# Sigmoid of beta made once, and both attention transposes ahead of the scores, in a recurrent-attention kernel on one core

## The edit

The sigmoid of all 16 heads' beta is made once, in 16 partitions, near the start. It is written to a DRAM tensor `sigmoids`, and each turn's 256 values are read from there, spread over 128 partitions, straight into `beta`; the exponential, sum, reciprocal and copy of each turn are gone. At a step's end TensorE transposes `att` of both heads first and then makes the scores that are left; ScalarE reads both transposes ahead of the exponentials of head 0; VectorE runs both `applied_last` back to back, and `attT_rest` ahead of the maxima, save that an odd step keeps the maximum of head 0 in front of them. `sigma` of the next step's first projection moves from the start of a step to the end of the one before. The product with Wo is made in two parts instead of four: one ahead of `update(2)`, one between `pv(1, 0)` and `pv(1, 1)`; none is left behind `update(0)` or behind `apply(3)`.

```diff
@@ -66,6 +66,8 @@
     LW = NW // NHP
     assert LW * NHP == NW and NB % 2 == 0
 
+    sigmoids = nc.dram_tensor("sigmoids", (H, DK), fp32, kind="Internal").ap()
+
     ctx = ExitStack()
     early, attn, late = ExitStack(), ExitStack(), ExitStack()
     with ctx:
@@ -119,11 +121,11 @@
         stats = att_mem[:, 0, :, :].rearrange("p a v -> p (a v)")[:, 0:NT * 6].rearrange("p (n s) -> p n s", s=6)
         mv = att_mem[:, 1, 0, 0:NT * 2].rearrange("p (n s) -> p n s", s=2)
         rstd = att_mem[:, 1, 1, 0:NT]
+        beta_all = att_mem[0:H, 0, 1, :]
         sig_kn = sb("sig_kn", [P, HU, 3, P], fp32, attn)
         mem = sb("mem", [P, HU, BPB, V1], fp32, attn)
         v_first = sb("v_first", [P, HU, BPB, V1], fp32, attn)
         delta1 = sb("delta1", [P, HU, BPB, V1], fp32, attn)
-        beta_raw = sb("beta_raw", [P, HW], fp32, attn)
         beta = sb("beta", [P, HW], fp32, attn)
         beta_1m = sb("beta_1m", [P, HW], fp32, attn)
         wo_hi = sb("wo_hi", [P, RUN, D], f32r, attn)
@@ -164,7 +166,7 @@
         xn_done, xnT_done, xT_hi_done, xT_done = sem("xn_done"), sem("xnT_done"), sem("xT_hi_done"), sem("xT_done")
         w_hi_done, w_lo_done = sem("w_hi_done"), sem("w_lo_done")
         wo_hi_done, wo_lo_done = sem("wo_hi_done"), sem("wo_lo_done")
-        beta_c_done = sem("beta_c_done")
+        betas_in, sigmoids_out = sem("betas_in"), sem("sigmoids_out")
         beta_e_done, beta_d_done, beta_r_done, beta_done = (sem("beta_e_done"), sem("beta_d_done"),
                                                             sem("beta_r_done"), sem("beta_done"))
         proj_done, proj_out = sem("proj_done"), sem("proj_out")
@@ -257,10 +259,13 @@
                     sp.dma_start(w_raw[:, i, :].rearrange("p (c n) -> p c n", c=NC),
                                  w.rearrange("(c p) n -> p c n", p=P)[:, :, bass.ds(n * HW, HW)])\
                       .then_inc(w_loaded[i], 16)
-                sp.dma_start(beta_raw[:, :], betas.rearrange("a h b v -> (a b) (h v)")
+
+            def load_beta(n):
+                sp.dma_start(beta[:, :], sigmoids.rearrange("(a h) v -> a (h v)", a=1)
                              [:, bass.ds(n * HW, HW)].to_broadcast((P, HW))).then_inc(beta_loaded, 16)
 
             load_block(0)
+            sp.dma_start(beta_all[:, :], betas.rearrange("a h b v -> (a b h) v")).then_inc(betas_in, 16)
             load_weights(0)
             for t in range(1, NB):
                 load_block(t)
@@ -283,12 +288,18 @@
                 sp.dma_start(idx_now[:, :], looked[:, bass.ds(n * LW, LW)]).then_inc(idx_now_in, 16)
 
             indices_in(0)
+            sp.wait_ge(beta_r_done, 1)
+            sp.dma_start(sigmoids[:, :], beta_all[:, :]).then_inc(sigmoids_out, 16)
+            sp.wait_ge(sigmoids_out, 16)
+            load_beta(0)
             sp.wait_ge(xnT_done, NB * NC)
             sp.dma_start(wo_raw[:, :, :], Wo.rearrange("(r p) n -> p r n", p=P)).then_inc(wo_loaded, 16)
             with sp.Fori(1, NHP) as n:
                 sp.wait_ge(w_lo_done, n * 3)
+                load_weights(n)
+                sp.wait_ge(vb_done, n * 2 * NB)
                 sp.wait_ge(beta_done, n)
-                load_weights(n)
+                load_beta(n)
                 sp.wait_ge(acc_done, n * (LUT + 1))
                 sp.dma_start(looked_f[:, bass.ds((n - 1) * LW, LW)], w_acc[:, :]).then_inc(looked_out, 16)
                 sp.wait_ge(looked_out, n * 16)
@@ -406,7 +417,7 @@
                     w, par, more = hp * NB + t + 1, (t + 1) % 2, not (last and t == NB - 1)
                     if more:
                         if t == NB - 1:
-                            pool.wait_ge(beta_c_done, hp + 2)
+                            pool.wait_ge(beta_loaded, 16 * hp + 32)
                         first_values(w, par)
                         scaled_values(w, par, 1)
                     if not (last and t == NB - 1):
@@ -431,7 +442,7 @@
                                             wo_hi[:, r:r + 2, :].bitcast(fp32), ALU.subtract).then_inc(wo_lo_done, 1)
 
             pool.wait_ge(zeros_set, 8)
-            pool.wait_ge(beta_c_done, 1)
+            pool.wait_ge(beta_loaded, 16)
             first_values(0, 0, first=True)
             scaled_values(0, 0, 1, first=True)
             scaled_values(0, 0, 2, first=True)
@@ -471,10 +482,6 @@
                 act.wait_ge(w_loaded[i], n * 16 + 16)
                 copy(w_hi[:, i, :], w_raw[:, i, :]).then_inc(w_hi_done, 1)
 
-            def beta_exp(n):
-                act.wait_ge(beta_loaded, n * 16 + 16)
-                nc.scalar.activation(beta_raw[:, :], beta_raw[:, :], ACT.Exp, scale=-1.0).then_inc(beta_e_done, 1)
-
             for i in range(3):
                 split_hi(0, i)
 
@@ -487,6 +494,8 @@
             for f in range(NC):
                 xT_out(f)
             std(slice(TPB, NT))
+            act.wait_ge(betas_in, 16)
+            nc.scalar.activation(beta_all[:, :], beta_all[:, :], ACT.Exp, scale=-1.0).then_inc(beta_e_done, 1)
 
             def fill_out(w, i, first):
 
@@ -640,11 +649,10 @@
                 fill(5)
                 if swap:
                     split_hi(hp + 1, V_)
-                    beta_exp(hp + 1)
                 if front:
-                    softmax_exp(u + 1, 0)
                     attT(0)
                     attT(1)
+                    softmax_exp(u + 1, 0)
                     if front2:
                         fill_out(u + 2, 0, False)
                 else:
@@ -658,7 +666,6 @@
                     for c in range(NC):
                         xT_out((i // 2 + 1) * NC + c)
             softmax_exp(0, 0)
-            beta_exp(0)
             fill_out(1, 0, False)
             copy(spare[:, 3:4], eps_t[:, :]).then_inc(g_done, 2)
             copy(spare[:, 4:5], eps_t[:, :]).then_inc(wo_out, 1)
@@ -716,6 +723,12 @@
             nc.vector.memset(v1[:, :, :, :, DK:V1], 1.0).then_inc(attT_out, 2)
 
 
+            def betas_sigmoid():
+                dve.wait_ge(beta_e_done, 1)
+                nc.vector.tensor_scalar(beta_all[:, :], beta_all[:, :], 1.0, None, ALU.add).then_inc(beta_d_done, 1)
+                dve.wait_ge(beta_d_done, 1)
+                nc.vector.reciprocal(beta_all[:, :], beta_all[:, :]).then_inc(beta_r_done, 1)
+
             def moments(t):
                 dve.wait_ge(x_loaded[t], 16)
                 for n in range(t * TPB, (t + 1) * TPB):
@@ -751,30 +764,10 @@
             inverse(slice(TPB, NT), 1)
             normalise(1)
 
-            def betas_sum(n):
-
-                dve.wait_ge(beta_e_done, n + 1)
-                nc.vector.tensor_scalar(beta_raw[:, :], beta_raw[:, :], 1.0, None, ALU.add).then_inc(beta_d_done, 1)
-
-            def betas_inverse(n, h):
-
-                dve.wait_ge(beta_d_done, n + 1)
-                cols = slice(h * DK, (h + 1) * DK)
-                done = nc.vector.reciprocal(beta_raw[:, cols], beta_raw[:, cols])
-                if h == HU - 1:
-                    done.then_inc(beta_r_done, 1)
-
-            def betas_copied(n, first=False):
-
-                dve.wait_ge(beta_r_done, n + 1)
-                if not first:
-                    dve.wait_ge(vb_done, 2 * NB * n)
-                nc.vector.tensor_copy(beta[:, :], beta_raw[:, :]).then_inc(beta_c_done, 1)
-
             def betas_ready(n):
 
-                dve.wait_ge(beta_c_done, n + 1)
-                nc.vector.tensor_scalar(beta_1m[:, :], beta_raw[:, :], -1.0, 1.0, ALU.mult, ALU.add).then_inc(beta_done, 1)
+                dve.wait_ge(beta_loaded, n * 16 + 16)
+                nc.vector.tensor_scalar(beta_1m[:, :], beta[:, :], -1.0, 1.0, ALU.mult, ALU.add).then_inc(beta_done, 1)
                 dve.wait_ge(beta_done, n + 1)
 
             def sigma(w, par, i, first=False):
@@ -894,8 +887,6 @@
                     if not front:
                         weights_rest(fills)
 
-                if front:
-                    sigma(w, 1 - par, 0)
                 other((0, 1))
                 mem_add(0)
                 if front:
@@ -903,8 +894,6 @@
                 other((2,))
                 applied(1)
                 other((3,))
-                if t == NB - 1 and not last:
-                    betas_copied(hp + 1)
                 pv(0, 0)
                 mem_add(1)
                 if front:
@@ -924,19 +913,16 @@
                     att_sum(h)
                 for h in range(HU):
                     applied_last(h)
+                for h in range(HU):
                     if front and h == (1 if with_wo else 0):
                         softmax_max(w, 0)
+                    attT_rest(h)
+                    if not front:
+                        hidden(0, h)
                 if front:
                     softmax_max(w, 1)
-                betas = t == NB - 2 and not last
-                if betas:
-                    betas_sum(hp + 1)
-                for h in range(HU):
-                    attT_rest(h)
-                    if betas:
-                        betas_inverse(hp + 1, h)
```

(31 more changed lines are left out.)

## The program it belongs to

```python
xn = layernorm(x)
q, k, v = xn @ Wq, xn @ Wk, xn @ Wv          # (8, 256, 16*128) each
beta = sigmoid(betas)                        # (1, 16, 1, 128)
def step(mem, z, qq, kk, vv):                # one segment of 64 rows
    att_dot = softmax(causal(qq @ kk.T / sqrt(128))) @ vv
    sq, sk = elu(qq) + 1, elu(kk) + 1
    att_mem = sq @ mem / (sq @ z)
    delta = vv - sk @ mem / (sk @ z)
    mem, z = mem + sk.T @ delta, z + sum(sk)
    att = beta * att_mem + (1 - beta) * att_dot
    return mem, z, att.reshape(8, 64, 16*128) @ Wo
g = silu(ffn(xn))      # gate, up and down weights are looked up in a table of 16 values
out = x + s * g        # s: the steps' outputs, which a reshape puts in other rows
```

## Baseline

| | |
|---|---|
| median of 3 runs | 926.67 us |
| profiled execution, its own time | 925.57 us |
| its span | 923.8 us |
| PE busy | 870.5 us (94%) |
| DVE busy | 662.8 us (72%) |
| POOL busy | 638.6 us (69%) |
| ACT busy | 558.2 us (60%) |
| chain that ended last | PE 61%, DVE 15%, ACT 11%, issue 9%, POOL 3% |

### One profiled run, no edit

The page is one execution under the profiler, slowest core; times in us unless marked ns, Lnnn a source line. Parts: engine busy times, 40 slices in busy tenths (PEclk is TensorE's granted clock), DMA queues, the critical chain, the costliest instruction groups (busy, mean ns, idle before and its releaser), DMA issues.

```text
span 923.8 us, 19440 instructions
## 1 busy us (share of the span) xinstructions
PE 870.5 (94%) x6130; PEld 793.0 (86%) x6130; DVE 662.8 (72%) x1697; ACT 558.2 (60%) x1290; POOL 638.6 (69%) x463
## 2 busy tenths in 40 slices
PE   4989999999999999999999999999999999889997
PEld 3768989798979898889888888989898988789997
DVE  7887786878677876877687868786778787643323
ACT  4766666667566666766566656675666575633332
POOL 4399959767786777677968597668867799413223
PEclk9999999999999999999999999999999999999999
DMA  7400001000100010001000100001000000000112
GB/s 235 132 1 1 2 23 44 1 0 0 64 1 0 0 64 1 0 0 64 1 0 0 48 17 0 0 10 55 1 0 0 24 1 1 13 24 12 45 45 58
DMA packets 20698, 22.91 MB, mean 25 GB/s; under 512 B 1600, under 2 KB 18336, under 8 KB 20640
## 3 DMA queue, kind: packets, MB, share of 16 engines
q1 hardware_dynamic: 20640, 22.31, 7.8%
HBM read 15.75 MB, written 2.10 MB: 19 GB/s over the span
## 4 chain that ended last, share of the span: by engine, by line
PE 61%; DVE 15%; ACT 11%; issue 9%; POOL 3%; DVEq 0%; DMA 0%; ACTq 0%; POOLq 0%
PE cb L1164 7%; PE pj L998 7%; PE pj L1000 6%; PE pj L999 6%; PE cb L1176 4%; PE sx L999 4%; PE sx L998 4%; PE sx L1000 4%; PE sx L1045 4%; ACT k_raw L458 2%; ACT prob L527 2%; PE tr L1204 2%; DVE delta L854 2%; ACT r_x L517 2%; ACT attT_hi L458 2%
## 5 line engine op out<-in xcount | busy, mean ns | idle before, releaser
L362 POOL TENSOR_SCALAR hit<-idx_now,small 128x544 f32<-128x544 int32 x128 | 284.1, 2220 | 9.4
L367 POOL TENSOR_TENSOR w_acc<-w_acc,hit 128x544 f32<-128x544 f32 x128 | 175.8, 1373 | 13.5 <-POOL hit L362 0.5
L592 ACT ACTIVATE att_mem<-cb,small 64x128 f32<-64x128 f32 x256 | 92.9, 363 | 54.3 <-DVE delta L854 49.7
L998 PE MATMUL pj<-xT_hi,w_hi 128*128 128x512 f32 x256 | 113.1, 442 | 13.1 <-ACT r_x L517 11.3
L376 POOL TENSOR_TENSOR v_first<-v,beta 64x256 f32<-64x256 f32 x64 | 48.9, 765 | 84.3 <-ACT v L458 52.6
L1000 PE MATMUL pj<-xT_hi,w_lo 128*128 128x512 f32 x256 | 101.9, 398 | 0.0
L999 PE MATMUL pj<-xT_lo,w_hi 128*128 128x512 f32 x256 | 101.4, 396 | 0.0
L854 DVE SCALAR_TENSOR_TENSOR delta<-cb,small,vb 64x128 f32<-64x128 f32 x256 | 89.8, 351 | 11.8
L889 DVE TENSOR_TENSOR attT_lo<-tr,attT_hi 128x512 fp32r<-128x512 f32 x64 | 69.6, 1112 | 36.8 <-ACT attT_hi L458 36.8
L527 ACT ACTIVATE prob<-sx,small 128x128 f32<-128x128 f32 x256 | 75.3, 408 | 34.0 <-DVE small L805 34.0
L451 POOL TENSOR_TENSOR hT_lo<-h_f,hT_hi 128x512 fp32r<-128x512 f32 x24 | 32.4, 1353 | 85.2 <-ACT hT_hi L458 85.2
(11 more groups left out here) (146 smaller groups left out, 2585.2 us busy)
## 6 DMA issues: line engine op xcount, KB each, us to landing
idx_now<-looked SPq DMA_DIRECT2D x8, 272.0 KB, 2.4
looked<-w_acc SPq DMA_DIRECT2D x8, 272.0 KB, 2.4
xn<-in_L_attn_x SPq DMA_DIRECT2D x4, 512.0 KB, 8.5
w_raw<-in_L_attn_Wk SPq DMA_DIRECT2D x8, 256.0 KB, 3.2
w_raw<-in_L_attn_Wq SPq DMA_DIRECT2D x8, 256.0 KB, 3.4
w_raw<-in_L_attn_Wv SPq DMA_DIRECT2D x8, 256.0 KB, 3.8
xn<-in_L_attn_Wo SPq DMA_DIRECT2D x1, 2048.0 KB, 9.6
x_in<-in_L_attn_x SPq DMA_DIRECT2D x16, 128.0 KB, 2.6
```

The source lines that it names most:

```text
L362: nc.gpsimd.tensor_scalar(hit[:, k % 2, :], idx_now[:, :], float(k), lut_bc[:, k:k + 1], ALU.is_equal, ALU.mult).then_inc(hit_done, 1)
L367: nc.gpsimd.tensor_tensor(w_acc[:, :], w_acc[:, :], hit[:, k % 2, :], ALU.add).then_inc(acc_done, 1)
L592: done = nc.scalar.activation(att_mem[rows, h, seg - 1, :], cb[h][rows, b * V1:b * V1 + DK], ACT.Copy, scale=r_den[rows, h, b:b + 1])
L998: mm(out_, a_hi, b_hi, start=first, stop=False)
```

## Timing with the edit

Run time went up by 1.4%.

The changed kernel takes 939.88 us (median of 4 runs, 938.97 to 940.42), the kernel before 926.79 us in the same runs. The ratio is 1.0137, with a 95% interval of 1.0119 to 1.0156. The profiled execution has a span of 937.2 us, and TensorE's mean granted clock is 0.995 in it, 0.996 before, so the clock explains about 1 us at most.

The account below looks back on a forecast made before the run. TensorE, busy 94% of the span, was taken to bound the kernel where the change acts. Odd steps +11, even steps +8, inner waits -13 and start -2 gave +4 us: 930 us, between 916 and 940.

Parts of the forecast that it names:

- Odd steps, the new wait at the transposes: End of odd steps, scores no longer covering: TensorE stands about 1.2 us against 0.2 before; net 0.7 us each, 11 us.
- The wait of 0.3 us at the third projection: Odd steps: TensorE's 0.32 us wait goes in exchange for the new one at the transposes of att.
- Odd steps, what is given back: ScalarE and VectorE start odd steps about 1 us earlier, so 0.8 us of inner waits goes in each, 13 us.
- Even steps, the end: Transposes of att, no part of Wo behind the last application: some 0.3 us of new wait in each even step.
- Even steps, the start: Behind update(0), where the part of Wo is gone: even steps meet a wait for delta, 0.6 us each.
- Beta: VectorE's work for beta, such as a 0.94 us reciprocal, goes; worth little in the loop as TensorE was not waiting.
- The 2 us allowed for the start: Gain before step 0, where the first turn's sigmoid stood ahead of it: 2 us allowed.
- The strongest way to the other side: Odd steps win their whole lead and even steps meet no wait for delta: 916 us; chance of faster 0.36.

## Afterwards

### Why the prediction had the direction, and where its steps failed

Slower was forecast, with 4 us, and slower by 13.1 us was measured; 939.88 us lies just under the upper end of the range, 940. The direction is in part luck. Once GpSimd's look-up additions are cut short in both kernels, the new orders, with all the waits that the prediction reasoned with, cost 1.8 us (910.66 against 908.89 us; the runs of the two, 909.45 to 911.0 and 906.87 to 910.21, overlap). The rest comes from a mechanism that it did not have. Below, a turn is four steps, t = 0 to 3; the even ones hold the product with Wo.

**The main cause.** The 13.1 us are lost because, with both new orders together, VectorE's operations with two operands in SBUF (the sums of `att`, `sigma`) meet GpSimd's two-input operations and last until those end, at places where TensorE has nothing left to do in between. The sums of `att` took 670 ns on average, before 503, and the first `sigma` operation behind `sig_k` 744 ns, before 448. With GpSimd's look-up addition cut to 8 of 544 columns in both kernels the changed one took 910.66 us and the one before 908.89 us: 1.8 us apart instead of 13.1. More cover helps as well: with one projection put ahead of the transposes the changed kernel took 929.29 us, 10.6 us less, with GpSimd's work as it was. One order without the other is no loss: with beta made once and `sigma` moved in all of them, the two parts of Wo alone gave 919.92 us and the transposes first alone 923.09 us, against 928.89 us with neither and 939.88 us with both. How much is stretched does not set the time alone: above their undisturbed length (that of the fastest fifth of each group) these sums and all the `sigma` operations lost about 51 us in the kernel before, 65 us in the one with the transposes first and Wo in four parts, which was the faster of the two, and 72 us in the changed one.

**Odd steps, the new wait at the transposes.** The prediction took 1.2 us of wait for the last sum of head 0 from the rows. The trace after has 1.17 us in one step, and 1.0 to 1.2 us in the others. This step was right. The wait of 0.3 us at the third projection did go in exchange: of 11.3 us of such waits 0.7 are left.

**Odd steps, what is given back.** The prediction counted 0.8 us of inner waits won in each odd step, 13 us in all, because ScalarE and VectorE start earlier, and so some 0.1 us of gain net in each. The odd steps became 0.2 us longer, 3.3 us in sum where 2 us less had been forecast. This is the larger miss. The 0.8 us were an allowance taken from no row, and they are not in the odd steps even where far less is stretched: with GpSimd's additions cut in both kernels, the odd steps of the changed one are 0.6 and 0.7 us longer (22.2 and 21.5 us against 21.6 and 20.8), which is the forecast's new wait less the old one, with nothing given back. What is won lies in the even steps there, 0.6 us each (25.8 us against 26.4). In the changed kernel as it is, `sigma` is stretched in odd steps as well (1.59 us instead of 0.42 in one t = 1 step).

**Even steps, the end.** The prediction said some 0.3 us of new wait at the transposes, though its own figures, 1.4 us moved ahead less the 1.2 us to spare, give 0.2. It is 0.8 us, and this term was mis-sized by a mechanism that the prediction did not have. It read when `att` was ready from a step in which the two sums took 1.06 us, and moved that time along. In the new order the sums fall beside GpSimd's addition or beside its products with beta, and take 1.91 or 1.76 us. With the additions cut they take 0.76 us, and the wait is gone.

**Even steps, the start.** The prediction expected 0.6 us of wait for `delta` in each even step once no part of Wo stands behind the first update. It came in the steps t = 2 only, with some 0.5 us at the matmuls (0.18 and 0.29 us in one step; the weight loads, from whose row the 0.6 us were read, waited 0.59 and 0.67), and again beside a stretched `sigma` (1.56 us at 390.86, GpSimd's addition from 390.81 to 392.15). With Wo in two parts but the scores first, even steps had no such wait, and the kernel took 919.92 us, 9.0 us less than with Wo in four parts and the scores first. So the rule behind the term, that losing this filler costs a wait, was wrong: here the wait came only where VectorE was stretched just then. Even steps grew by 0.4 and 1.5 us (t = 0 and t = 2), where 0.5 us each had been forecast, 12.2 us in sum over all of them where the forecast had 8. Of the 9.9 us between 930 and 939.88 us about 4 come from the even steps and about 5 from the odd ones.

**Beta.** That the sums and reciprocals were not worth anything in the loop agrees with the kernel that has only beta made once and `sigma` moved: a turn of four steps is not shorter (98.1 us against 97.5), and its time is 928.89 us against 926.08, a ratio of 1.0021 (1.0008 to 1.0034). The 2 us allowed for the start were not there: the first step starts 1.1 us later, in that kernel too. The 3.1 us got back behind the last step's start, a stretch that the prediction did not look at, make up for it, so the total does not show this miss.

**The strongest way to the other side**, 916 us, asked for two things: the odd steps keep their lead and the even steps meet no wait for `delta`. Its own terms, with the lead of 1 us in place of 0.8 and no wait for `delta`, add up to about 918. The kernel with the scores first, beta made once, `sigma` moved and Wo in two parts had shorter odd steps and no such wait, and took 919.92 us. It was a real possibility of one part, and not of both orders together.

The Trainium skill, GPSIMD Engine Reference, section Key points, says that GpSimd shares its SBUF interfaces with VectorE and that there is contention "with DVE instructions in a 2-port perf mode or with two SBUF inputs". The traces agree for VectorE's operations with two SBUF inputs: `att<-att,att_mem` lasts 0.41 us when it runs freely and up to 1.58 us beside GpSimd's addition, which has two inputs as well.

What stays open: why a GpSimd addition falls on a given VectorE operation in one order and misses it in the other. It follows from when each starts in a turn, and no run moved GpSimd's look-ups alone. The cut additions also shorten GpSimd's whole look-up (busy 482.5 us instead of 630.7), which shifts its other work; that this shift by itself changes nothing is argued from TensorE's waits in the trace after, none of which names GpSimd, and not shown. How much of the loss needs the move of `sigma` is open too: it was in every kernel that had beta made once. And the gains of one order alone may in part be luck of timing, as GpSimd's additions fall on other VectorE operations in each order; neither order was run alone with the additions cut.

### What to carry to other kernels

Two changes of order that each take away cover at the same place have to be costed together: in the even steps here either the scores or a part of Wo was enough ahead of the transposes, and with neither TensorE waited 0.8 us. When an operation of VectorE is about to become what TensorE waits for, read its longest duration too, not only its mean, and look at what GpSimd runs beside it; in these traces an operation with a PSUM operand was never stretched, and one beside GpSimd's one-input look-up hardly ever. A wait that is covered costs nothing even where the operation is stretched: the same 1.91 us of sums cost 0.89 us in one order and nothing in the other.

### What the runs showed of the hardware that was not expected

- A VectorE operation with both tensors in SBUF takes 0.41 us (128x256, f32) and up to 1.58 us when a two-input operation of GpSimd runs beside it. In the trace after 21 of the 22 stretched sums of `att` overlap such an operation, and each of the 21 ends 0.28 to 0.29 us behind the end of one, whenever it had started; the last and shorter `sigma` operation ends 0.15 us behind. So they look held until it is done rather than slowed down.
- GpSimd's one-input operation (`hit<-idx_now`, 2.1 us) does not do this: 39 of the 42 undisturbed sums of `att` in the trace after ran beside one. Nor are VectorE's operations that read PSUM stretched: `mem<-cb,mem` has 415 to 428 ns in all 128 cases of the trace after, 77 of them beside a two-input operation of GpSimd.
- The effect is large in sum: cutting GpSimd's additions, in a kernel that has TensorE busy for 94% of its span, took 17.6 us off the kernel before (926.44 to 908.89) and 29.2 us off the changed one.
